# Row scatters of an attention and mixture-of-experts kernel in four quarters, each begun when the one in front has landed

## What was changed

The 16 scatters of a duo are cut into four quarters of four. Each quarter has a semaphore of its own, and GpSimd waits for the full count of the quarter in front before it issues the next one; between duos nothing is waited for beyond `place_no`. Whoever waited for the whole duo now waits for its last quarter, which implies the others. The order of instructions on every engine stays as it was; three waits a duo are added on GpSimd, 24 semaphores are added, and everything else, stage two included, is the same.

```diff
+QUARTERS = 4
+QUARTER = DUO * TOP_K // QUARTERS
...
-        rows_sent = [sem(f"rows_sent{d}") for d in range(DUOS)]
+        rows_sent = [[sem(f"rows_sent{d}_{q}") for q in range(QUARTERS)] for d in range(DUOS)]
...
             def scatter(duo):
                 for j in range(DUO * TOP_K):
-                    c = 2 * duo + j // (G * TOP_K)
+                    c, q = 2 * duo + j // (G * TOP_K), j // QUARTER
+                    if j % QUARTER == 0 and q > 0:
+                        pool.wait_ge(rows_sent[duo][q - 1], 16 * QUARTER)
                     pool.indirect_dma_start(
                         slots[:, :], bass.IndirectOffsetOnAxis(ap=place_no[:, duo % PLACES_RING, j:j + 1], axis=0),
                         rows[:, c % ROWS_RING, j // TOP_K % G, :], None, bounds_check=SLOTS - 1, oob_is_err=False,
-                    ).then_inc(rows_sent[duo], 16)
+                    ).then_inc(rows_sent[duo][q], 16)
...
-                        pool.wait_ge(rows_sent[duo], 16 * DUO * TOP_K)
+                        pool.wait_ge(rows_sent[duo][-1], 16 * QUARTER)
...
-                    dve.wait_ge(rows_sent[(a - ROWS_RING) // 2], 16 * DUO * TOP_K)
+                    dve.wait_ge(rows_sent[(a - ROWS_RING) // 2][-1], 16 * QUARTER)
...
-                        dve.wait_ge(rows_sent[duo - PLACES_RING], 16 * DUO * TOP_K)
+                        dve.wait_ge(rows_sent[duo - PLACES_RING][-1], 16 * QUARTER)
```

More of the change, by code:

```diff
@@ L340, in _ @@
                         if not may_be_full(d):
-                            pool.wait_ge(rows_sent[d], 16 * DUO * TOP_K)
+                            pool.wait_ge(rows_sent[d][-1], 16 * QUARTER)
                     pool.wait_ge(last_counted, 1)
```

## The computation

```python
x = x + xattn(layernorm(x), ctx)          # 16 heads of 8; state = kh^T @ vh per batch of 64 tokens
h = layernorm(x)
weights = softmax(h @ W_router.T + b_router)
top_vals, top_idx = top_k(weights, 2)
# each expert takes the first 1280 tokens, in token order, that chose it
hmid = relu(einsum('ceh,ehi->cei', inputs_tokens, experts_inter))
out = einsum('cei,eih->ceh', hmid, experts_out) * inputs_weights
x = x + combined                           # rows of out added at their tokens
```

## Baseline

| | us |
|---|---|
| median of 3 runs (lowest, highest) | 461.76 (460.45, 463.28) |
| the profiled execution | 463.2 |
| its span, first to last instruction | 461.5 |
| mean granted TensorE clock in it | 0.797 |
| TensorE matmul busy / VectorE / ScalarE / GpSimd | 313.0 / 227.5 / 209.3 / 221.1 |
| stage one, to the first load of slots | 265.7 |
| stage two | 195.8 |

### One profiled run, no edit

One profiled execution on the slowest core, in us unless ns is written; L12 is line 12 of the kernel. 1 busy time (PEld: TensorE's weight loads), 2 busy tenths in 40 slices (PEclk: granted clock), 3 DMA queues, 4 the chain that ended last, 5 costly groups with the idle time before them and its releaser, 6 DMA issues. The chain is left out here.

```text
span 461.5 us, 6711 instructions
## 1 busy us (share of the span) xinstructions
PE 313.0 (68%) x2204; PEld 262.3 (57%) x2204; DVE 227.5 (49%) x873; ACT 209.3 (45%) x427; POOL 221.1 (48%) x197
## 2 busy tenths in 40 slices
PE   1879767656647637737750759999999998876000
PEld 1557545535535425526540559999999988876000
DVE  3577950933933933924833656545545544432000
ACT  2555731623623623525621226667677664643000
POOL 3000076075174174273273002838686867768682
PEclk9988977575775877576965559999999999898555
DMA  6026231241241332231100062555574654334331
GB/s 202 9 70 162 73 120 53 68 126 47 68 126 47 90 110 62 77 104 41 30 16 23 23 175 58 94 128 76 99 148 76 101 89 39 31 28 36 28 34 17
DMA packets 50707, 34.68 MB, mean 75 GB/s; under 512 B 4701, under 2 KB 46298, under 8 KB 50672
## 3 DMA queue, kind: packets, MB, share of 16 engines
q1 hardware_dynamic: 35120, 22.75, 17.5%
q0 software_dynamic: 14592, 11.16, 16.4%
q10 hardware_dynamic: 960, 0.33, 0.3%
HBM read 18.82 MB, written 16.58 MB: 77 GB/s over the span
## 5 line engine op out<-in xcount | busy, mean ns | idle before, releaser
L323 POOL DMA_INDIRECT slots_dram<-rows,place_no x96 | 93.7, 976 | 149.3 <-DVE place_no L685 107.6
L363 POOL DMA_INDIRECT out_dram<-y_sb,token x80 | 124.0, 1549 | 82.2 <-ACT y_sb L463 38.8
L763 DVE SCALAR_TENSOR_TENSOR hid_lo<-ps,hid_hi 128x1024 fp32r<-128x1024 f32 x40 | 49.0, 1225 | 59.2 <-ACT hid_hi L453 54.4
L820 PEld LDWEIGHTS ps<-wr_mid,x1t 128*128 128x128 f32 x128 | 23.8, 276 | 61.6 <-issue 32.3
L453 ACT ACTIVATE hid_hi<-ps 128x1024 fp32r<-128x1024 f32 x40 | 41.1, 1028 | 37.3 <-PE ps L891 35.3
L820 PE MATMUL ps<-wr_mid,x1t 128*128 128x8 f32 x128 | 24.6, 321 | 48.6 <-issue 27.4
L840 PE MATMUL ps<-wkv_sb,ct_sb 128*128 128x256 f32 x128 | 52.1, 509 | 6.5 <-DMA ct_sb<-ctx_t_dram 5.5
L889 PE MATMUL ps<-xgt_hi,wi_hi 128*128 128x256 f32 x160 | 48.9, 306 | 0.6 <-DVE xgt_lo L749 0.6
L910 PE MATMUL ps<-hid_hi,wo_hi 128*128 128x256 f32 x160 | 49.2, 308 | 0.0
L911 PE MATMUL ps<-hid_lo,wo_hi 128*128 128x256 f32 x160 | 46.2, 288 | 0.0
L890 PE MATMUL ps<-xgt_lo,wi_hi 128*128 128x256 f32 x160 | 45.9, 287 | 0.0
(11 more groups left out here) (118 smaller groups left out, 612.3 us busy)
## 6 DMA issues: line engine op xcount, KB each, us to landing
xg<-slots_dram SPq DMA_DIRECT2D x8, 576.0 KB
ct_sb<-ctx_t_dram SPq DMA_DIRECT2D x16, 256.0 KB, 3.7
out_dram<-rows SPq DMA_DIRECT2D x16, 256.0 KB, 2.5
x_sb<-x_dram SPq DMA_DIRECT2D x15, 256.0 KB, 3.5
wi_sb<-w_in_dram SPq DMA_DIRECT2D x8, 256.0 KB
wo_sb<-w_out_dram SPq DMA_DIRECT2D x8, 256.0 KB
slots_dram<-rows,place_no POOLq DMA_INDIRECT x96
out_dram<-y_sb,token POOLq DMA_INDIRECT x80
```

Source lines behind the costliest of these rows:

```text
L323: pool.indirect_dma_start(slots[:, :], bass.IndirectOffsetOnAxis(ap=place_no[:, duo % PLACES_RING, j:j + 1], axis=0), rows[:, c % ROWS_RIN ...
L363: pool.indirect_dma_start(out[:, :], bass.IndirectOffsetOnAxis(ap=token[:, e, j:j + 1], axis=0), y_sb[:, e % 2, j, :], None, compute_op=AL ...
L763: dve.scalar_tensor_tensor(hid_lo[:, i % 2, :], [ps0, ps1][i % 2][:, :], 0.0, hid_hi[:, i % 2, :].bitcast(F32), ALU.max, ALU.subtract).the ...
L820: ins = pe.matmul(ps_logit[:, l % 2 * G + g, :], x1t[:, P * g:P * (g + 1)], wr_mid[:, :], start=True, stop=True)
```

## On the chip

The kernel now needs 9.8% less time.

The changed kernel takes 416.61 us (median of 4 runs, 415.55 to 421.53) against 461.42 us of the kernel before in the same comparison: a ratio of 0.902, 95% interval 0.896 to 0.909. Forecast were 424 us, range 406 to 455. The profiled execution took 416.0 us with a span of 414.3 us, 47.2 us shorter than the 461.5 of before.

What follows compares the result with a forecast made beforehand. Scatter streams from GpSimd were taken to hold TensorE's semaphore increments, stalling six odd steps by about 70 us in all. Savings of 33 + 5 = 38 us off 463.2 gave 425, stated as 424 us, range 406 to 455.

Steps and rivals of the forecast that it cites:

- rival one: Stage one: hold almost vanishes, GpSimd bounds at 25 us a duo without idle before its first scatter; 410 us, chance 0.16.
- The gap behind a quarter: GpSimd between quarters: next quarter starts 1.9 us after the last scatter's end, 3.1 with loads of x and context beside it.
- The steps: Stage one: odd steps of 13 to 15 us, held until two pauses; even steps near 13 us.
- The distance of duos: Stage one: duos 27.2 us apart instead of 33.9, bound by the steps; 33 us less over five intervals.
- The end of stage one: Sixth duo's first scatter to first load of slots: 33.4 us instead of 38.45, 5 us less (3 to 8).
- Stage two: After the first load of slots: same work, its 195.8 us stay.
- Rival three: Stage one: stall has nothing to do with the scatters, longer scattering is hidden; no change, 463 us, chance 0.07.
- rival four: Stage one: hold ends only after GpSimd rests 2.5 us, so it lasts to the duo's end; 492 us, chance 0.10.
- Rival two: Stage one: a pause lets only one increment through, odd steps end at the third pause; 451 us, chance 0.11.
- The passage on the rule: Skill's rule that DMA never contends with compute engines: scatters could not cause the stall, only added waits would be left.

Runs made afterwards that it cites:

- stream probe: Kernel before plus 16 scatters with all indices past the end, issued by GpSimd one behind the other where no scatter ran: 482.41 us.
- filler: Kernel before with a GpSimd memset of 128x2300 values between quarters instead of the wait for landing: 415.35 us, ratio 0.894.
- its repetition: The changed kernel timed again without any edit, against the kernel before: 418.63 us, ratio 0.889.
- eighths: The changed kernel with a duo's scatters in eight pieces of 2 instead of four of four: 463.0 us, ratio 0.998 to the kernel before.
- the even pace: Kernel before with a GpSimd memset of 128x400 values between every two scatters, 1.6 us from start to start: 405.47 us, ratio 0.873.
- Thirds: The changed kernel with a duo's scatters in pieces of 6, 5 and 5 instead of four of four: 421.8 us, ratio 0.906 to the kernel before.

## Afterwards

### Why the prediction was right, step by step

The mechanism was right where it counted: TensorE is held by the stream, pauses release it, and the wait on GpSimd costs less than it frees. The stream probe and the filler show both halves. The sum came out partly by luck: 416.6 us lies between the forecast's 424 and rival one's 410, a little nearer to the rival, and it was rival one's sign that came (no idle time on GpSimd before a duo's first scatter). By the terms of the sum, on the profiled executions:

- **The gap behind a quarter.** Taken as 1.9 us, 3.1 with loads beside it; measured 1.9 to 2.2 us thirteen times and 2.4 to 3.5 us five times (one of these, 2.73 us, with no load beside it). Right as a whole; no run shows the 0.3 us for the count to arrive by itself.
- **The steps.** Odd steps of 13 to 15 us and even steps near 13 were forecast. Even steps came at 12.4 to 13.7 us (step 16: 14.8). Odd steps came at 12.8 to 13.8 three times, and three times at 8.7 to 9.9, because the hold did not show in them at all. The forecast had every odd step wait for two pauses.
- **The distance of duos.** Forecast 27.2 us; it is (193.99 - 58.56) / 5 = 27.1 us. The number is right by luck; its reason was wrong. I had the steps bound, with the next duo waiting for `place_no`, and the longer scattering hidden behind them. The steps needed only 24.8 us for two and GpSimd needed 27.1, so this overlap failed: GpSimd's chain bounds from the first scatter on, as in rival one. It lies above that rival's 25.3 us by 9 us over the five duos: the five gaps of 2.4 us and more, all but one with loads beside them, give 5 us, the other gaps, at 2.1 us instead of 1.9, give 2, and scatters that took up to 1.4 us instead of 0.97 give the other 2.
- **The end of stage one.** This term was mis-sized: 5 us forecast. From the sixth duo's first scatter to the load of slots 28.4 us remain (222.39 - 193.99) of 38.45, so 10 us are gained. I let the end of step 16 wait for the last pause; the steps had run ahead, were done at 206.55, and the load waited for the last landing instead.
- **Stage two.** Taken as unchanged; it is 191.9 us instead of 195.8. The windows from the first load of slots to the first L363 (L367 after), before and after:

```profile
265.70:285.30 19.60, 14.90 (x98) 13.17 (x99) 12.00 (x56) 8.02 (x16) 0.05 (x1) 0.69 0.37 104
```

```profile
222.40:238.70 16.30, 12.49 (x81) 11.20 (x82) 6.62 (x12) 6.91 (x14) 0.00 (x0) 0.73 0.43 123
```

  Before, VectorE did 12.0 us of work in 56 instructions there, the rest of the last duo's routing among them; after, 6.6 us in 12. The routing had been finished while GpSimd still scattered. That the 3.3 us of this window come from it is read from the rows and was not tried by itself, but the other profiles bear it out. In four of the fourteen (the change, its repetition, eighths, the even pace) the chunks' last L545 (or its counterpart) lies 15.8 us or more ahead of the load of slots; there the first result follows 16.3 to 16.9 us behind the load, and stage two takes 191.9 to 193.2 us. In the other ten it lies 5.0 to 5.7 us ahead; there it is 18.3 to 20.0 us and 194.3 to 196.6. Thirds, whose load of slots came at 222.33, is one of the ten (196.1 us).

Together 33.8 + 10.0 + 3.9 less 0.6 for a later first duo are 47.1 us, where I had 38. Rival three (no link with the scatters) fell to the stream probe, rival four (GpSimd must rest) to the filler. Rival two (one increment a pause) is not seen: pauses are at least 6.7 us apart, and three of them do not fit into odd steps of 8.7 to 13.8 us. The prediction also read its own rows low where it gives the stall: 22.2 - 9.4 is 12.8 us, not 11 to 12, and over the six odd steps it is nearer 80 us than 70; no term of the sum rests on that. The passage on the rule stands so: the Trainium skill ("SBUF — State Buffer", Who interferes with whom) says that a DMA never contends with a compute engine; here 16 scatters without a byte of payload made VectorE wait for TensorE for 15.4 us, so the measurement decides, at least for this form of DMA at this pace.

What stays open: by which path GpSimd's indirect DMAs hold TensorE. The stream probe excludes the payload. Accumulating scatters don't hold it, but at 1.85 us apart they are also slower than the 1.6 us at which the even pace is free, so for them form and pace aren't told apart; plain DMAs held nothing at 0.55 us apart. Nor was it tried whether the even pace would do as well with idle time instead of memsets.

### What to carry to other kernels

When several engines idle together and their waits name no releaser, compare the same step with and without each background stream beside it, and then move or add the stream by itself: sixteen DMAs that write nothing were enough to show the cause. An engine that only issues DMAs can be worth slowing down. Spacing the issues evenly was better than pausing after groups (a ratio of 0.873 against 0.889 to 0.902), but the useful pace has a sharp edge and has to be measured on both sides.

### What the runs showed that I had not expected

Row scatters 1.28 us apart held TensorE's results back by up to 15 us; at 1.4 us apart most of the loss was still there (456 us), and at 1.6 us it was gone (405 us). I had expected a pause of 1.5 us without data to be necessary. While held, TensorE still started a matmul every 0.7 us in the stream probe. The chain of GpSimd, which I had thought hidden, became the bound. And a gain of 3.9 us came in a stage that the change doesn't touch, most likely because work that used to overlap its beginning was out of the way.
